# V product of tile 2 of batch 0 issued ahead of the attention of batch 1, with the logits of tiles 2 and 3 woven into it, and two PSUM banks exchanged

### What does this kernel compute?

```python
# x, ctx: (4, 512, 512); U: (8, 512, 64); V: (8, 64, 512); W1: (512, 512); W2: (512, 8)
xq, cq = fp8_quant_dequant(layernorm(x)), fp8_quant_dequant(ctx)
x = x + tanh(g_xattn) * (einsum('bmk,bkn->bmn', xq, cq) + mask)
y = layernorm(x)
h = relu(y @ W1 + b1)
alpha = softmax(h @ W2 + b2)
vx = einsum('krd,bsd->bskr', V, y)
x = x + tanh(g_ffn) * einsum('bsk,kdr,bskr->bsd', alpha, U, vx)
```

### What was edited?

The V product of tile 2 of batch 0 goes in front of batch 1's attention. The eight logit matmuls of tiles 2 and 3 are put between its matmuls, two at a time after four matmuls, and no longer between those of the attention. The product takes bank F[0] in place of F[3], and tile 0 of batch 1's attention takes F[3] in place of F[0]. The output product of tile 0 writes F[0], so it now waits for the weighing of tile 2 (`z_ready` at 3). The order of the other engines is as before.

```diff
             if b == 1:
-                return (F[0], F[1], G[2], F[2])[t]
+                return (F[3], F[1], G[2], F[2])[t]
             return G[t % 3]
 
         def v_bank(b, t):
-            return (G[0], G[1], F[3], F[2])[t] if b == 0 else F[t]
+            return (G[0], G[1], F[0], F[2])[t] if b == 0 else F[t]
...
             def o_products(b, t):
                 pe.wait_ge(zT_landed[t], 16 * (b + 1))
-                if b == 0 and t == 2:
-                    pe.wait_ge(z_ready, T)
+                if b == 0 and t in (0, 2):
+                    pe.wait_ge(z_ready, 3 if t == 0 else T)
...
             for e in range(1, C):
                 hidden_part(0, 1, e)
-            small = logit_products(0, 5, 1, (2, 3))
+            pe.wait_ge(relu_ready, C + 1)
+            v_products(0, 2, logit_products(0, 4, 2, (2, 3)))
             pe.wait_ge(cq_ready, 3)
             pe.wait_ge(xqT_landed[0], xq_turns(1, 0))
             for t in range(2):
-                pe.wait_ge(relu_ready, C + t + 1)
-                attend_part(1, t, (0, 1), small)
+                attend_part(1, t, (0, 1))
             pe.wait_ge(cq_ready, 4)
             for t in range(2):
-                attend_part(1, t, (2, 3), small).then_inc(attn_ready, 1)
+                attend_part(1, t, (2, 3)).then_inc(attn_ready, 1)
             for t in range(2, T):
-                attend(1, t, small)
-            v_products(0, 2)
+                attend(1, t)
             v_products(0, 3)
```

### What did one profiled run look like?

One profiled execution on the slowest core, in us unless ns is written; L12 is line 12 of the kernel. 1 busy time (PEld: TensorE's weight loads), 2 busy tenths in 40 slices (PEclk: granted clock), 3 DMA queues, 4 the chain that ended last, 5 costly groups with the idle time before them and its releaser, 6 DMA issues.

```text
span 213.7 us, 2983 instructions
## 1 busy us (share of the span) xinstructions
PE 181.8 (85%) x1107; PEld 112.5 (53%) x1107; DVE 145.8 (68%) x268; ACT 111.5 (52%) x152; POOL 49.9 (23%) x92
## 2 busy tenths in 40 slices
PE   0480437499999989888999999899999999999994
PEld 0220436387976766333888544344764444484443
DVE  0799997799949699979967665895676561005623
ACT  2089978699897742459648947212114731212200
POOL 3178969541000000050035230004513000000000
PEclk9999996889999999999999999999999999999999
DMA  3899999000050220458940047982004884000752
GB/s 98 341 387 387 386 300 269 1 3 2 0 52 0 52 49 11 87 77 168 222 126 3 0 94 151 140 211 93 0 3 78 166 181 165 3 0 0 140 156 101
DMA packets 50417, 25.14 MB, mean 118 GB/s; under 512 B 43105, under 2 KB 43361, under 8 KB 50401
## 3 DMA queue, kind: packets, MB, share of 16 engines
q1 hardware_dynamic: 50112, 24.93, 46.6%
q10 hardware_dynamic: 290, 0.01, 0.1%
HBM read 11.57 MB, written 4.19 MB: 74 GB/s over the span
## 4 chain that ended last, share of the span: by engine, by line
PE 53%; DVE 17%; SPq 14%; DMA 8%; ACT 4%; issue 2%; DVEq 0%
PE prod L956 14%; PE prod L958 14%; PE prod L960 14%; SPq L273 6%; PE side L997 5%; DMA zT<-z 4%; DMA cx<-in_ctx 3%; PE side L1075 3%; SPq L246 2%; DVE cq L699 2%; DVE cx L687 2%; SPq L242 2%; PE prod L986 2%; DVE bn L713 2%; DVE cx L786 2%
## 5 line engine op out<-in xcount | busy, mean ns | idle before, releaser
L387 POOL TENSOR_TENSOR x<-x,tmask 128x512 f32<-128x512 f32 x16 | 19.9, 1268 | 38.6 <-DVE cq L699 38.5
L960 PE MATMUL prod<-yT,W_lo 128*128 128x256 f16 (+1 forms) x88 | 27.4, 312 | 0.0
L958 PE MATMUL prod<-yT,W_hi 128*128 128x256 f16 (+1 forms) x88 | 27.4, 312 | 0.0
L956 PE MATMUL prod<-yT,W_hi 128*128 128x256 f16 (+1 forms) x88 | 27.4, 312 | 0.0
L956 PE MATMUL prod<-UT_hi,zT 128*128 128x512 f16 (+1 forms) x64 | 23.9, 373 | 2.6 <-DMA zT<-z 2.6
L958 PE MATMUL prod<-UT_lo,zT 128*128 128x512 f16 (+1 forms) x64 | 23.9, 373 | 0.0
L960 PE MATMUL prod<-UT_hi,zT 128*128 128x512 f16 (+1 forms) x64 | 23.9, 373 | 0.0
L956 PE MATMUL prod<-VT_hi,yT 128*128 128x512 f16 x56 | 21.2, 379 | 0.7 <-DVE x L708 0.7
L960 PE MATMUL prod<-VT_hi,yT 128*128 128x512 f16 x56 | 21.2, 379 | 0.0
L958 PE MATMUL prod<-VT_lo,yT 128*128 128x512 f16 x56 | 21.2, 379 | 0.0
L1075 PEld LDWEIGHTS side<-W,hT 128*128 128x128 f32 x128 | 19.7, 189 | 2.3 <-ACT hT L489 0.6
(11 more groups left out here) (150 smaller groups left out, 389.0 us busy)
## 6 DMA issues: line engine op xcount, KB each, us to landing
out<-x SPq DMA_DIRECT2D x15, 256.0 KB, 2.4
x<-in_x SPq DMA_DIRECT2D x6, 512.0 KB, 8.1
cx<-in_ctx SPq DMA_DIRECT2D x3, 1024.0 KB, 14.2
cx<-in_ctx SPq DMA_DIRECT2D x2, 512.0 KB, 9.5
hT<-in_L_ffn_W SPq DMA_DIRECT2D x1, 1024.0 KB, 13.3
x<-in_x SPq DMA_DIRECT2D x1, 1024.0 KB, 15.3
yT<-in_L_ffn_V SPq DMA_DIRECT2D x1, 1024.0 KB, 14.1
zT<-in_L_ffn_U SPq DMA_DIRECT2D x4, 256.0 KB, 9.5
```

Source lines behind the costliest of these rows:

```text
L387: g.tensor_tensor(xt, xt, tmask[:, b, :], ALU.add).then_inc(mask_added, 1)
L956: mm(dst, a_hi(c), m_hi(c), start=(c == 0), stop=False)
L958: mm(dst, a_hi(c), m_lo(c), start=False, stop=False)
L960: last = mm(dst, a_lo(c), m_hi(c), start=False, stop=(c == 3))
```

### How fast was the old version?

| what | value |
|---|---|
| time, median of 3 runs | 215.66 us (215.27 to 215.71) |
| the profiled execution | 215.46 us, span 213.7 us |
| TensorE busy | 181.8 us, 85% of the span |
| VectorE busy | 145.8 us, 68% |
| ScalarE busy | 111.5 us, 52% |
| granted TensorE clock over the span | 0.984 |

### What was predicted before the run?

VectorE and the transfer behind it, not TensorE, were taken to bound the kernel where the change acts. The 215.66 us before plus a 1.35 us later first attention addition gave 217.0 us, range 216.4 to 217.6.

### Faster or slower?

The kernel now needs 0.65% more time.

The changed kernel takes 216.81 us (median of 5 runs, 216.50 to 217.18) against 215.48 us before (5 runs in the same comparison, 215.09 to 215.71). The ratio is 1.0065, with a 95% interval of 1.0047 to 1.0082: it is slower. The profiled execution took 217.18 us with a span of 215.4 us, the longest of the five.

The account below looks back on a forecast made before the run.

Parts of the forecast that it names:

- The path, through VectorE's order to the transpose: Batch 1's first attention addition starts late; VectorE's unchanged order has no slack, so zT of tile 2 lands about 98.3, not 96.92.
- one term of the sum: The 1.35 us delay of batch 1's first attention addition, added whole to 215.66 us.
- The early V product earns nothing: V product of tile 2 ended long before VectorE weighed it; having it earlier brings nothing while VectorE's order stays.
- The size of the delay: Ahead of batch 1's attention, product and logits take 4.05 us, so VectorE's first addition starts 1.35 us later.
- that nothing behind 96.92 us absorbs the delay: After tile 2's output product starts, TensorE waits only 0.8 us more in all, so the delay reaches the end.
- The way to the other side: Tile 2's transpose, once shifted, lands in 3.3 us, returning 1.45 us; kernel ends at 215.6 us; within 0.2% given 0.07.

### Why was the prediction right?

The time forecast was 217.0 us, in a range of 216.4 to 217.6; 216.81 us was measured, against 215.48 us before. The path, through VectorE's order to the transpose, was right. That the time came within 0.2 us is partly luck: one term of the sum was too large, and what lay ahead of the change made up for it in the profiled execution.

**The main cause.** The change puts 12 V matmuls and eight logit matmuls, 4.04 us of TensorE, ahead of batch 1's attention. VectorE, which takes the first attention addition next in its fixed order, has to wait 1.28 us for it, and the delay reaches the transpose of z that TensorE waits for. Two comparisons show it. With the V product in front but the logits put back between the attention matmuls, VectorE did not wait and the kernel took 215.48 us against 215.31 before. With the old order and old banks and matmuls that nobody reads ahead of the attention, 12 of them left VectorE's first addition without a wait (214.53 us); 19 of them made it wait 1.36 us (216.52 us). The seven more take 1.5 us of TensorE, but it is VectorE's delay that counts: in both kernels TensorE had to wait for VectorE further back (0.56 and 0.51 us, at 105.90 and 107.75 us), and for no transpose.

**The early V product earns nothing.** It was argued that VectorE comes to weigh tile 2 long after its product is done, so having it sooner is worth nothing. So it was: 7.34 us lay between the first attention addition and that weighing, against 7.33 us before.

**The size of the delay.** Eight plain steps of 0.217 us and four of 0.58 us, 4.05 us, were to put the first addition 1.35 us later. The product measured 4.04 us, and the addition came 1.36 us later relative to the weighing ahead of it. By the same sum about 0.1 us of slack is left to VectorE behind the product alone, so its 2.6 us fit and the logits' 1.4 us did not.

**The banks and their new wait.** The wait of the first output product for the weighing of tile 2 was expected, and expected to cost nothing of itself. It measured 0.81 us, and the same 0.81 us stood in the kernel with the logits put back between the attention matmuls, which was level with before. With the banks put back and the order left changed, the kernel took 217.42 us, since the V product then had to wait 0.66 us for the last hidden product to be read.

**The step that was off: that nothing behind 96.92 us absorbs the delay, with the transpose at its old 4.76 us.** The transpose took 4.50 us, and TensorE's later wait for z of batch 1 fell from 0.77 to 0.55 us. Together 0.48 us came back, so the sum behind the change is 1.36 - 0.48 = 0.9 us, not 1.35. That the waits behind were small was true (0.8 us before); that nothing in them gives way was not. In the profiled execution 0.8 us more came from ahead of the change: TensorE's granted clock was 0.50 from 40 to 45 us and 0.84 from 45 to 50, against 0.66 and 1.00 before. The code ahead of this point is the same in all eight profiled kernels of this study, and the weighing of tiles 0 and 1 behind it began anywhere from 81.36 to 82.17 us, late (81.81 and 81.90) in two kernels that had no part of the change. How much of the 1.33 us between the medians is this clock can't be told from single profiles. Two kernels, with and without the change, that both carried twelve extra tiny matmuls in TensorE's wait ahead of the V product of tile 3 differed by 1.25 us, but they differed in the transpose of tile 2 too (4.6 and 3.0 us).

**The way to the other side.** The rival was that the transpose, once shifted, would land in 3.3 us and give 1.45 us back. In the changed kernel it took 4.50 us. A shorter one is real: with twelve idle matmuls added to the old kernel it landed in 3.0 us. It came with an instruction load that had moved ahead of it (see below on the hardware), not with a shift of the transpose. In the changed kernel that load came 96.0 to 96.5 us, inside the transpose issued at 94.27. But the price of the rival was too high by far. In the old kernel with twelve idle matmuls, and in the one with twelve tiny ones, the attention of batch 2 began only 0.27 us earlier than before, counted from the weighing of tiles 0 and 1 ((112.59 - 81.37) - (112.46 - 81.51) with the idle ones). With 19 idle matmuls the delay was the changed kernel's and the transpose landed in 3.0 us, and that attention began 114.31 - 81.90 = 32.41 us behind the weighing, against 114.49 - 82.17 = 32.32 us in the changed kernel with its 4.50 us. TensorE waits for VectorE's additions on this way, and the shorter transpose earns next to nothing.

### What carries over to other kernels?

Filling an engine's wait with work that it must do anyway is free only as long as the consumer next in line is still busy: here there was room for 2.6 us ahead of the attention and not for 4.0. Work moved forward pays only if its own consumer was waiting for it; look at the consumer's order first, and change that order too or leave both. A transfer that gets shorter gives back only what the next limit leaves: 1.7 us off one transpose brought the attention of batch 2 forward by 0.27 us here. Compare several profiles before a difference under a microsecond is put down to a cause, since stretches that no edit touched moved by 0.8 us here.

### What was not expected of the hardware?

**A DMA transpose took longer where an instruction load fell into it.** The profile has a queue of kind "instruction" that moves 16 KB at a time (nine times, 0.15 MB over the kernel before). From 80 us on, every transpose of one z tile that had no such load in it landed in 3.0 to 3.4 us, in all eight profiles. Fourteen that had one in them, early or in the middle, took 3.7 to 4.8 us, all but one of them over 4.1: 4.8 with the load at 94.5 us and 4.4 with the one at 133.5 (before), 4.5 and 4.2 (changed), 4.6 and 4.3 (changed, with tiny matmuls). Two cases took no longer: the transpose of tile 3 of batch 0, queued right behind the long one (3.2 to 3.4 us in five kernels, the same load in it), and those in which the load came in their last half microsecond (3.0 and 3.2 us). That the load is the cause is borne out by moving it: the transpose of tile 2 of batch 0 took 3.0 us in the three kernels where the load fell ahead of it, the old one with 12 or 19 idle matmuls and the old one with twelve tiny ones. So adding instructions made the kernel faster: 214.53 us with 12 idle matmuls and 214.69 with twelve tiny ones, against 215.3, most of it by the later load, which no longer fell into a transpose of batch 1 that TensorE waited for (0.77 us before; none and 0.20 us then).

The Trainium skill's "Runtime: NRT & Kernel Launch", section Instruction fetch mechanics, says that an engine's sequencer fetches its instructions in blocks of 16 KiB through a DMA queue of its own, and that the cost is mostly hidden; the size agrees with the rows here, while the cost was not hidden where a transpose that TensorE waited for was in flight. "DMA: Bandwidth & Descriptors", section Issuing engines are not separate DMA queues, of the Trainium skill says that DMAs started by the scalar, sync or gpsimd engine run on the same 16 DMA engines and interleave. The transpose is such a DMA; that it loses its time to the load on these engines would fit, but no run here shows it. What the load does to the transpose inside, and what sets its moment, stays open: twelve more matmuls moved it by 5 us in the old kernel, and in the changed one by 0.8 us, no more than the whole execution was ahead by.

**The clock fell behind the long wait.** In the changed kernel with the twelve tiny matmuls ahead of the V product of tile 3, TensorE was busy for 0.33 of the 2.50 us from 86.0 to 88.5 us, and the stretch behind it, 88.5 to 92.5, was granted 0.58, so the lower level (1.2 GHz) for most of it. These two stretches, with their length, the busy times and counts of PE, PEld (weight load), DVE, ACT and POOL, then the granted clock, DMA share and GB/s:

```profile
86.00:88.50 2.50, 0.33 (x13) 0.23 (x10) 2.50 (x5) 0.00 (x0) 0.00 (x0) 1.00 0.79 153
88.50:92.50 4.00, 4.00 (x11) 1.52 (x12) 3.55 (x14) 2.83 (x4) 0.19 (x1) 0.58 0.19 36
```

The V product of tile 3 then took 92.79 - 88.50 = 4.29 us in place of 2.6, and it cost next to nothing: the transpose that the output product of tile 2 needs landed at 93.5 + 4.6 = 98.1 us, and that product began at 98.10. In the changed kernel itself, with a wait of 2.46 us at the same place, the clock stayed at 1.00.
